# Mask additions in four pieces, maxima and gate spreads in bf16, in an eight-core decoder kernel

**Trace summary.** How to read it: one execution, slowest core, us unless ns; L and a number is a source line. 1 busy time by engine, 2 the same in 40 slices (tenths; PEclk the granted TensorE clock), 3 DMA queues, 4 the chain that set the end, 5 groups by cost and what they waited for, 6 DMA issues and landing times. The chain is left out here.

```text
span 489.7 us, 9138 instructions; the slowest of 8 cores (484.4 to 489.7 us)
## 1 busy us (share of the span) xinstructions
PE 450.0 (92%) x3081; PEld 292.6 (60%) x3081; DVE 327.2 (67%) x703; ACT 257.3 (53%) x512; POOL 192.1 (39%) x390
## 2 busy tenths in 40 slices
PE   9699977999999979987789989999999999997996
PEld 8366664899999868977553333333333333334785
DVE  5578927999899626625577776676776767664532
ACT  4889830444443526635455656776576555553321
POOL 1074500877777431322284994332232322330100
PEclk9889999999999998999789989999999999999999
DMA  6850012333100029524500027550050000000800
GB/s 138 285 156 2 0 43 73 109 111 108 37 1 1 1 45 294 122 79 119 129 17 1 0 68 161 137 127 1 1 127 2 2 0 1 2 1 0 260 1 9
DMA packets 20808, 33.95 MB, mean 69 GB/s; under 512 B 4985, under 2 KB 12590, under 8 KB 20762
## 3 DMA queue, kind: packets, MB, share of 16 engines
q1 hardware_dynamic: 20362, 32.53, 24.8%
q0 software_dynamic: 400, 0.84, 0.9%
HBM read 20.63 MB, written 0.11 MB: 42 GB/s over the span
## 5 line engine op out<-in xcount | busy, mean ns | idle before, releaser
L2142 DVE TENSOR_TENSOR cross_top<-cross_a_ps,cross_top 125x448 f32<-125x448 f32 x154 | 88.8, 619 | 53.1 <-PE cross_a_ps L1803 53.1
L2000 ACT ACTIVATE cross_p<-cross_s_ps 125x896 f32<-125x896 f32 x96 | 87.6, 914 | 59.6 <-PE cross_s_ps L1855 59.4
L1511 POOL TENSOR_TENSOR cross_ring<-cross_ring,cross_shift 125x224 f32<-125x224 f32 x87 | 63.8, 769 | 29.2 <-ACT cross_shift L1485 18.5
L2081 POOL COPY cross_v<-all_v 125x64 f32<-125x64 f32 x96 | 22.7, 239 | 98.0 <-PE cross_o_ps L1875 96.4
L1453 PE MATMUL cross_o_ps<-cross_ctx_n,cross_ring 125*112 125x129 f32 x384 | 57.1, 276 | 0.7 <-ACT cross_ring L1496 0.7
L1875 PE MATMUL cross_o_ps<-cross_p,cross_v 125*20 125x224 f32 x768 | 55.7, 362 | 1.0 <-ACT cross_p L2000 1.0
L1453 PEld LDWEIGHTS cross_o_ps<-cross_ctx_n,cross_ring 125*112 125x112 f32 x384 | 52.2, 176 | 3.7 <-ACT cross_ring L1496 1.4
L1803 PE MATMUL cross_a_ps<-cross_s_y,keys_k_y 128*128 128x448 bf16 x186 | 51.4, 354 | 2.9 <-DVE cross_top L2142 1.3
L1855 PE MATMUL cross_s_ps<-cross_s_x,all_k_both 128*128 128x448 bf16 x192 | 53.8, 362 | 0.0
L1418 PE MATMUL cross_s_ps<-cross_q,context_ctx_t 128*125 128x224 f32 x192 | 51.4, 358 | 1.5 <-PEq L31 1.5
L1855 PE MATMUL cross_s_ps<-cross_s_y,keys_k_y 128*128 128x448 bf16 x192 | 52.4, 355 | 0.0
(11 more groups left out here) (367 smaller groups left out, 794.7 us busy)
## 6 DMA issues: line engine op xcount, KB each, us to landing
experts_w<-in_L_ffn_W SPq DMA_DIRECT2D x8, 512.0 KB, 10.9
cross_ctx_n<-in_ctx_n SPq DMA_DIRECT2D x4, 750.0 KB
all_k_both<-keys_k_hi SPq DMA_DIRECT2D x32, 93.8 KB
all_k_both<-keys_k_mid SPq DMA_DIRECT2D x32, 93.8 KB
cross_mask<-in_mask SPq DMA_DIRECT2D x4, 656.2 KB
keys_k_y<-all_hidden SPq DMA_DIRECT2D x4, 656.2 KB
context_ctx_t<-in_ctx_t SPq DMA_DIRECT2D x3, 750.0 KB, 10.4
experts_gu<-in_L_ffn_gate_up_w SPq DMA_DIRECT2D x4, 512.0 KB
```

The lines of the kernel that those rows point to most:

```text
L1511: nc.gpsimd.tensor_tensor(ring[:, m % RING, :], ring[:, m % RING, :], shift[m // KT % 2][:, :], ALU.add).then_inc(shifted_p, 1)
L2000: nc.scalar.activation(p[m % NP][:, :, :], s_ps[0:KP, 2 * (m % 2):2 * (m % 2) + 2, 0:GQ], ACT.Exp)\
L2081: nc.gpsimd.tensor_copy(v_1[:, m % NV, :, 0:DH].rearrange("p (k h) c -> p k h c", k=2), keys.v[:, b, 2 * t:2 * t + 2, 32 * g:32 * g + 32] ...
L2142: nc.vector.tensor_tensor(top[n % 2][:, k, :], bank, top[n % 2][:, k, :], ALU.max)\
```

**Starting point.**

| | us |
|---|---|
| device time, median of 3 runs (lowest to highest) | 491.96 (491.18 to 495.2) |
| profiled execution: its own time / span of the slowest core | 491.36 / 489.7 |
| spans of the 8 cores | 484.4 to 489.7 |
| busy: TensorE matmul / weight load | 450.0 / 292.6 |
| busy: VectorE / ScalarE / GpSimd | 327.2 / 257.3 / 192.1 |
| TensorE busy of 310 to 370 us / of 370 to 430 us | 60.00 / 60.00 |
| granted TensorE clock, 290 to 296 us (1.00 is 2.4 GHz) | 0.72 |
| undisturbed merge of the maxima on VectorE (L2146) | 0.62 |
| eight clock-keeping instructions (four matmuls) after the first row (L83) | 2.08 |
| each of the four splits of the first row on VectorE (L2159 to L2165) | 0.16 to 0.18 |

**Computes.**

```python
# six residual stages; the change acts in the last two
x = x + mamba(layernorm(x)); x = x + xattn0(layernorm(x), ctx); x = x + gelu_moe(layernorm(x)); x = x + gru(layernorm(x))
# second cross attention: 32 heads of 4, 56 queries, 1500 keys
scores = einsum('bqhd,bkhd->bhqk', qp, kp) / sqrt(4)
mask = key_padding_mask[:, None, None, :] | attn_mask[None, None, :, :]
attn = softmax(where(mask, -1e9, scores), axis=-1)
x = x + einsum('bhqk,bkhd->bqhd', attn, vp).reshape(B, 56, 128) @ Wo + bo
# last expert layer: 8 experts, 2 of them per token
probs = clip(e / (sum(e) + 1e-8), 1e-8, 1); dense_gate = top-2 of probs, others 0
for eid in range(8):
    xe = xf * dense_gate[:, eid:eid+1]
    gate, up = split(xe @ gate_up_w[eid].T); out += (silu(gate) * up) @ down_w[eid].T
```

**Change tried.** GpSimd's mask additions for the batch entries 2 and 3 are cut into four pieces each, put at eight steps of its loop. The running maxima are kept as bf16, transposed as bf16 and reduced to one bf16 row; the three-way split of that row (VectorE for the first, GpSimd for the others) and four clock-keeping matmuls after the first row are left out. The constant rows of the keys' second side become one load of 8 rows instead of loads of 3 and 5, with the mask rows moved from 3 to 8. In the last expert stage the gates are split by VectorE into three bf16 parts (rows 0, 32 and 64 of a 96-row operand), so that transposes and spreads are bf16 matmuls. Index changes that follow from the moved rows and semaphore declarations are cut.

```diff
         dw = r.sb("dw", [128, E, J, D])
-        gate_t = r.sb("gate_t", [E, NTOK])
-        pick = r.sb("pick", [E, E, 128])
+        gate_t = r.sb("gate_t", [96, NTOK], BF16)
+        pick = r.sb("pick", [96, E, 128], BF16)
+        parts, rest = r.sb("parts", [TT, NT, 96], BF16), r.sb("rest", [TT, NT, E])
+        turner = r.sb("turner", [TT, TT], BF16)
...
+                pool.wait_ge(router.ordered, 2)
+                nc.gpsimd.memset(parts[:, :, :], 0.0).then_inc(zeroed, 1)
+                nc.gpsimd.tensor_copy(turner[:, :], ident[0:TT, 0:TT]).then_inc(zeroed, 1)
                 nc.gpsimd.memset(pick[:, :, :], 1.0).then_inc(picked, 1)
-                pool.wait_ge(picked, 1)
-                nc.gpsimd.affine_select(out=pick[:, :, :], in_=pick[:, :, :], compare_op=ALU.is_equal, fill=0.0,
-                                        base=0, pattern=[[-1, E], [0, 128]], channel_multiplier=1)\
-                    .then_inc(picked, 1)
+                for k in range(3):
+                    pool.wait_ge(picked, k + 1)
+                    rows = pick[32 * k:32 * k + 32, :, :]
+                    nc.gpsimd.affine_select(out=rows, in_=rows, compare_op=ALU.is_equal, fill=0.0,
+                                            base=0, pattern=[[-1, E], [0, 128]], channel_multiplier=1)\
+                        .then_inc(picked, 1)
...
                 router.tensor(pe, xn, wr, logit_ps)
-                norm.keep_clock(y_ps, 17)
-                router.turn(pe, ident, turned_ps)
+                norm.keep_clock(y_ps, 19)
+                pe.wait_ge(zeroed, 2)
+                pe.wait_ge(split, 4)
+                for t in range(NT):
+                    mm = nc.tensor.matmul(turned_ps[0:96, TT * t:TT * t + TT], parts[:, t, :], turner[:, :],
+                                          start=True, stop=True)
+                mm.then_inc(turned, 1)
...
                 nc.scalar.preload_act_table_set("silu_and_others")
-                act.wait_ge(router.turned, 1)
-                nc.scalar.activation(gate_t[:, :], turned_ps[0:E, 0:NTOK], ACT.Copy).then_inc(gates_copied, 1)
+                act.wait_ge(turned, 1)
+                nc.scalar.activation(gate_t[:, :], turned_ps[0:96, 0:NTOK], ACT.Copy).then_inc(gates_copied, 1)
...
                 router.vector(dve, logit_ps)
+                dve.wait_ge(router.gates, 1)
+                dve.wait_ge(zeroed, 1)
+                p = router.p
+                nc.vector.tensor_copy(parts[:, :, 0:E], p[:, :, :]).then_inc(split, 1)
+                dve.wait_ge(split, 1)
+                nc.vector.tensor_tensor(rest[:, :, :], p[:, :, :], parts[:, :, 0:E], ALU.subtract).then_inc(split, 1)
+                dve.wait_ge(split, 2)
+                nc.vector.tensor_copy(parts[:, :, 32:32 + E], rest[:, :, :]).then_inc(split, 1)
+                dve.wait_ge(split, 3)
+                nc.vector.tensor_tensor(parts[:, :, 64:64 + E], rest[:, :, :], parts[:, :, 32:32 + E], ALU.subtract)\
+                    .then_inc(split, 1)
...
     ALONE = 6
+    AHEAD = 64 - S
+    HIDE_PARTS = 4
...
-    def hide_alone(self, pool, b):
-        self.nc.gpsimd.tensor_tensor(self.hidden[:, b, :], self.hidden[:, b, :], self.attn_mask[:, :], ALU.add)\
+    def hide_alone(self, pool, b, part):
+        n = S2 // self.HIDE_PARTS
+        at = slice(n * part, n * part + n)
+        self.nc.gpsimd.tensor_tensor(self.hidden[:, b, at], self.hidden[:, b, at], self.attn_mask[:, at], ALU.add)\
...
         sp.wait_ge(self.keys.k_alone, 4 * NKC)
-        sp.wait_ge(self.keys.hid_alone, 1)
+        sp.wait_ge(self.keys.hid_alone, self.keys.HIDE_PARTS)
...
         s_y = [r.sb(f"s_y{i}", [128, G, HG, S], BF16) for i in range(3)]
-        zero, turner = r.sb("zero", [1, 1], BF16), r.sb("turner", [HP, HP], BF16)
+        zero, turner = r.sb("zero", [1, 1], BF16), r.sb("turner", [128, 128], BF16)
...
         keys.rest_alone = w_rep[:, :, :, :].rearrange("p g k c -> p (g k c)")[:, 0:KC]
-        top = [r.sb(f"top{i}", [KP, 2, GQ]) for i in range(2)]
-        rows, row_rest = r.sb("rows", [HP, 4]), r.sb("row_rest", [HP, 4])
-        row = r.sb("row", [HP, 4, 3], BF16)
+        top = [r.sb(f"top{i}", [KP, 2, GQ], BF16) for i in range(2)]
+        row = r.sb("row", [HP, 4], BF16)
...
         o_ps, den_ps = r.ps("o", [128, 512]), r.ps("den", [128, 512])
+        turned_ps = den_ps[:, :].bitcast(BF16)
...
                   13: (16, 17), 14: (17, 18), 15: (18, 20), 16: (20, 22), 17: (22, 24)}
+        HIDES = {18: (2, 0), 19: (2, 1), 21: (2, 2), 22: (2, 3), 23: (3, 0), 24: (3, 1), 25: (3, 2), 27: (3, 3)}
...
                 laid.fourth(sp)
-                sp.wait_ge(keys.hid_alone, 2)
+                sp.wait_ge(keys.hid_alone, 2 * keys.HIDE_PARTS)
...
                         pe.wait_ge(q_left, G)
+                        pe.wait_ge(ones_set, 3)
...
                     for q in range(4):
-                        mm = nc.tensor.transpose(den_ps[0:HP, 128 * q:128 * q + KP], top[n % 2][:, 0, HP * q:HP * q + HP],
-                                                 ident[0:KP, 0:KP])
+                        mm = nc.tensor.transpose(turned_ps[0:HP, 128 * q:128 * q + KP], top[n % 2][:, 0, HP * q:HP * q + HP],
+                                                 turner[0:KP, 0:KP])
...
-                    if n == 0:
-                        pe.wait_ge(ones_set, 3)
-                    pe.wait_ge(row_split, 4 * n + 4)
+                    pe.wait_ge(row_max, n + 1)
                     for q in range(4):
-                        mm = nc.tensor.matmul(den_ps[0:3, HP * q:HP * q + HP], row[:, q, :], turner[:, :],
+                        mm = nc.tensor.matmul(den_ps[0:1, HP * q:HP * q + HP], row[:, q:q + 1], turner[0:HP, 0:HP],
...
                         lay_row(0)
-                        norm.keep_clock(s_ps[:, 0, :], 4)
...
                     b, g = divmod(n, G)
-                    nc.scalar.activation(s_y[b % 3][0:3, g, :, :], den_ps[0:3, 0:GQ].rearrange("p (h s) -> p h s", s=S),
+                    nc.scalar.activation(s_y[b % 3][0:1, g, :, :], den_ps[0:1, 0:GQ].rearrange("p (h s) -> p h s", s=S),
...
                 nc.gpsimd.memset(v_1[:, :, :, :], 1.0).then_inc(ones_set, 1)
-                nc.gpsimd.tensor_copy(turner[:, :], ident[0:HP, 0:HP]).then_inc(ones_set, 1)
+                nc.gpsimd.tensor_copy(turner[:, :], ident[:, :]).then_inc(ones_set, 1)
...
-                def split_row(n):
-                    pool.wait_ge(row_max, n + 1)
-                    pool.wait_ge(row_ready, n)
-                    nc.gpsimd.tensor_copy(row[:, :, 0], rows[:, :]).then_inc(row_split, 1)
-                    pool.wait_ge(row_split, 4 * n + 1)
-                    nc.gpsimd.tensor_tensor(row_rest[:, :], rows[:, :], row[:, :, 0], ALU.subtract).then_inc(row_split, 1)
-                    pool.wait_ge(row_split, 4 * n + 2)
-                    nc.gpsimd.tensor_copy(row[:, :, 1], row_rest[:, :]).then_inc(row_split, 1)
-                    pool.wait_ge(row_split, 4 * n + 3)
-                    nc.gpsimd.tensor_tensor(row[:, :, 2], row_rest[:, :], row[:, :, 1], ALU.subtract)\
-                        .then_inc(row_split, 1)
...
-                        pool.wait_ge(row_split, 4)
-                    if m > 2 and reducing(m - 4) is not None:
-                        split_row(reducing(m - 4))
+                        pool.wait_ge(row_max, 1)
...
                         keys.alone(pool, keys.ALONE + k // 4, k % 4)
...
                         laid.end_x(pool, 1)
-                        keys.hide_alone(pool, 2)
-                    elif m == 21:
-                        keys.hide_alone(pool, 3)
+                    if m in HIDES:
+                        keys.hide_alone(pool, *HIDES[m])
...
                     if n:
-                        dve.wait_ge(row_split, 4 * n)
-                    nc.vector.tensor_reduce(rows[:, :], den_ps[0:HP, :].rearrange("p (q k) -> p q k", q=4)[:, :, 0:KP],
+                        dve.wait_ge(row_ready, n)
+                    nc.vector.tensor_reduce(row[:, :], turned_ps[0:HP, 0:512].rearrange("p (q k) -> p q k", q=4)[:, :, 0:KP],
                                             AX.X, ALU.max, negate=True).then_inc(row_max, 1)
-                def split_first_row():
-                    dve.wait_ge(row_max, 1)
-                    nc.vector.tensor_copy(row[:, :, 0], rows[:, :]).then_inc(row_split, 1)
-                    dve.wait_ge(row_split, 1)
-                    nc.vector.tensor_tensor(row_rest[:, :], rows[:, :], row[:, :, 0], ALU.subtract).then_inc(row_split, 1)
-                    dve.wait_ge(row_split, 2)
-                    nc.vector.tensor_copy(row[:, :, 1], row_rest[:, :]).then_inc(row_split, 1)
-                    dve.wait_ge(row_split, 3)
-                    nc.vector.tensor_tensor(row[:, :, 2], row_rest[:, :], row[:, :, 1], ALU.subtract)\
-                        .then_inc(row_split, 1)
```

(38 more changed lines are left out.)

**After the run.** New time over old: 0.9665, so faster.

The changed kernel takes 476.08 us (median of 4 runs, 475.44 to 477.58) against 491.96 us before; the ratio is 0.9665, with a 95% interval of 0.9605 to 0.9726.

The account below looks back on a forecast made before the run. The prediction took TensorE to pace the second cross attention, busy without a pause from 316 to 430 us. Terms of 3.9, 4.3, 2.5 and 1.7 us made 12.4, less one for overlap: 480.6 us, range 477 to 485.5.

Parts of the forecast that it names:

- the steady units: Second cross attention, 15 turns: bf16 transposes fall from 0.64 to 0.36 us, shorter merge trims a little; 4.3 us less.
- an early unit: Second cross attention: dropping GpSimd's 1 us split in six steps, called worth little outside its busy stretch before 290 us.
- the stall: Near 290 us: mask additions in pieces and a bf16 merge end 2.4 us idle and 1.5 us slow work; 3.9 less.
- the first row: Second cross attention's start: four vector operations of about 0.2 us and 2.08 us of clock-keeping matmuls go; 2.5 us less.
- the last stage: Last expert stage: bf16 gate spreads, 0.57 to about 0.2 us, save 2.5 us, splitting costs 0.8; 1.7 us less.
- The one microsecond taken back for overlap: Whole sum: one us taken off the 12.4 us of gains for terms that overlap.
- The opposite case: Mask pieces hold VectorE in eight places at 0.75 us, TensorE at half clock through first units; gains eaten, 497 us.

**Why the prediction was right in direction and too small.**

The main cause is the bf16 maxima with one row that needs no split: with them alone the median core took 476.3 us instead of 487.1, 10.8 of the whole change's 14.2 us. By the changed stages alone, as profiled, it is 9.2 (mean of four undisturbed cores) of 12.2 us. With that row but float32 maxima the kernel gained 3.4 us, so most of it comes with the type of the maxima: their merge and their transposes.

The mask pieces alone gave 4.0 us and the bf16 gates alone 2.7. The three add up to 17.5 and not 14.2, for two reasons. Pieces and maxima shorten the same two units: alone the pieces took 3.0 us off them (mean of the cores), on top of the maxima 1.6. And every comparison with the kernel before holds some 1.5 to 1.9 us from outside the changed stages (see the last but one paragraph of this section), which the sum counts three times.

**The sum: near, by errors that offset each other.** The forecast was terms of 12.4 us, less one for overlap, so 11.4 us and a time of 480.6. The two changed stages shortened by 12.2 us (mean of eight cores, profiled executions: cross attention 217.3 to 206.3, last expert stage 37.6 to 36.4). Against the terms, the steady units gave 1.5 us more, and an early unit that was put at nothing gave 0.6; the stall gave 0.6 less, the first row 1.2 less and the last stage 0.5 less. The one microsecond taken back for overlap had no counterpart. That the terms nearly met the measured sum is in part luck. The time itself fell by 15.9 us, to just below the predicted range, and what exceeds the 12.2 lies in stages that the change leaves alone or in how far the slowest core was behind the others.

**The stall near 290 us, predicted 3.9 us: right on the cores where the clock fell, and not due to the pieces alone.** The prediction said that a whole mask addition of 3.0 us held VectorE's merge, that TensorE then idled 2.4 us and ran at half clock. On core 7 the two units shortened by 4.6 us, 3.8 beyond the steady gain; the mean over the eight cores is 3.3. On three of eight cores the kernel before never fell to half clock in the second of them (11.49 us, like a steady unit), and there the stall was 2.4 us. Merely dropping the row splits, with whole additions and float32 maxima, took the first of the two from 13.92 to 13.00 us, and no core was at half clock in the next (11.49 us); with bf16 maxima and whole additions the stall was down to 12.76 - 11.10 = 1.7 us. What holds VectorE is GpSimd's running operation: a float32 merge took 3.05 us where it began 0.44 us after the 3.01 us addition, 2.14 us where it began 1.37 us after, and 0.62 alone; a bf16 merge took 2.12 us where it began 1.16 us after, and 0.39 alone. The Trainium skill (SBUF — State Buffer, Who interferes with whom) states that a VectorE instruction with two SBUF inputs contends with a GpSimd instruction that reads SBUF, and that the port pair they share is locked exclusively; by that rule the merge waits until the addition ends, and the trace agrees: before, the addition ended at 290.67 and the merge at 291.15 us; with the bf16 merge beside a whole addition the two ended at 281.56 and 281.82.

**Steady units, predicted 0.3 us on 15, measured 0.39: the term that was sized too small.** The step said that four bf16 transposes cost 0.36 us instead of 0.64 and that the shorter merge trims a little, which left next to nothing for the merge. Start to start, the transposes took 304.76 - 304.19 = 0.57 us before and 305.51 - 305.19 = 0.32 after, so 0.25; the merge, 0.62 to 0.39 us, took 0.14 more off the time between the last score matmuls and the transposes. Over 15 units that is 5.8 us and not 4.3. With one row without a split but float32 maxima the units stayed at 11.49 us, so the split was not in it. The merge and the first operation behind the transposes, before (transposes at 304.19) and after (transposes at 305.19), core 7:
```profile
303.51 0.62 DVE L2146 TENSOR_TENSOR cross_top<-cross_top 125x448 f32<-125x448 f32 x1
304.76 0.58 PE L1875 MATMUL cross_o_ps<-cross_p,cross_v 125*20 125x224 f32 x8
```
```profile
304.65 0.39 DVE L2156 TENSOR_TENSOR cross_top<-cross_top 125x448 bf16<-125x448 bf16 x1
305.51 0.58 PE L1902 MATMUL cross_o_ps<-cross_p,cross_v 125*20 125x224 f32 x8
```

**The early units, not in the sum.** The prediction called GpSimd's split of 1 us worth little outside its busy stretch and gave nothing for that stretch. There the second unit's merge took 1.31 us beside GpSimd's key splits; the unit fell from 12.18 to 11.61 us with the row splits gone, and to 11.16 with the maxima in bf16, 0.6 us more than a steady unit gained. That was a term put at nothing.

**The first row, predicted 2.5 us: measured 1.3.** From the first transposes to the second the cores' mean went from 13.4 to 12.3 us, and 0.25 us came ahead of them. The step read 2.08 us for the clock-keeping matmuls at the half clock of core 7; on a core at full clock they took 1.16, and the stretch gave 12.45 - 11.18 = 1.27 us. Of the 0.8 us of the four splits only 0.36 came out there (first transposes to row, 2.56 us on core 0 before and 2.20 on core 3 after), as TensorE still has the clock-keeping matmuls ahead of the row to finish. On six of the eight cores TensorE falls to half clock here (stretches of 12.1 to 13.8 us), as it did on five before. The matmuls left out did not prevent that: put back, they made the mean stretch 13.9 us, with seven cores at half clock.

**The last expert stage, predicted 1.7 us: 1.9 on core 7, 1.2 on average, by two errors that offset each other.** The step was that a spread falls from 0.57 us to 0.2, 2.5 us in all, less 0.8 for four splitting operations. An expert fell by 0.66 us (3.04 to 2.38): the spread fell by 0.47 us, from 0.57 to 0.10, and not by 0.37, and the down projection's products behind it shortened too, from 0.95 to 0.77 us. On the chain that ended last, before and after (core 7):
```profile
469.46 0.57 PE experts_gate_ps L436 x2
470.03 0.95 PE experts_y_ps L457 x4
```
```profile
455.58 0.10 PE experts_gate_ps L449
455.68 0.77 PE experts_y_ps L470 x4
```
That and the first spreads are some 4.3 us (1.8 net and the 2.5 that follow). And 2.5 us came back before the gates: 0.84 for the splits, 1.1 for two normalising operations on VectorE beside GpSimd's three selections of 3.43 us, the rest at half clock around the variance matmul. These are the lines before:
```profile
455.15 0.45 DVE L110 SCALAR_TENSOR_TENSOR experts_xn<-experts_xn,all_gamma,all_inv 128x224 f32<-128x224 f32 x1 [1.64 <-ACT all_inv L94]
455.64 0.34 DVE L493 TENSOR_SCALAR experts_xn<-experts_xn,all_beta 128x224 f32<-128x224 f32 x1
```
They became 0.87 and 1.05 us. The prediction left out that the selections would hold VectorE. On three of the eight cores (0, 3 and 6) TensorE, after that wait, was at half clock while it ran the clock-keeping matmuls ahead of the gates, and the stage took 37.0 to 37.8 us instead of 35.8 to 35.9.

**What is not the change's.** The first expert stage took 36.8 to 38.8 us on the eight cores before (mean 37.9) and 35.4 after. Its code hardly changed, and with pieces alone or gates alone, where it is untouched, all undisturbed cores but one (38.0 us, with a spell of half clock) took 35.4 or 35.5 as well. In the profiled execution of before all eight cores ran at a granted clock of 0.81 for 8 to 15 us there, and two of them at half clock for some 3 us, as core 1 shows for the 0.81 (start:end, then busy us of each engine, granted clock, DMA share, GB/s), first before, then with pieces alone:
```profile
194.00:206.00 12.00, 12.00 (x76) 11.79 (x75) 6.31 (x14) 7.37 (x16) 3.76 (x4) 0.81 0.56 122
```
```profile
194.00:206.00 12.00, 12.00 (x90) 11.96 (x89) 8.91 (x19) 7.34 (x18) 4.53 (x4) 1.00 0.56 124
```
So 2.5 us of the difference between the two profiled executions (mean of eight cores) is that execution's clock; the other unchanged stages took 1.0 us more after. The 0.81 is the level that the Trainium skill (TensorE: Matmul & The Clock Gate, Part 1) gives for a peak-current limit (13/16 of full clock) that takes a whole die; no run here shows its trigger, and in this case the level also came on two cores of a die (2 and 3, with pieces alone) while the other two (0 and 1) were spared. Compared with the kernel before, the changed kernel and each of the six variants measured gained 1.5 to 1.9 us more by median core span than the second cross attention and the last expert stage together had shortened in the profiled executions. That this excess is nearly the same whatever was changed points to the kernel before and not to a part of the change; whether its other executions ran the first expert stage at 0.81 too stays open.

**The opposite case** (eight pieces each holding VectorE, and half clock through the first units, 497 us) did not come: after the first unit's no merge took over 0.52 us on any core, and every core's units took 11.0 to 11.2 us from the second on.

**What to carry to other kernels.**

Where a small VectorE operation on the critical path runs beside long GpSimd operations, price it by what is left of the longest of them, and ask of each new GpSimd operation whom it will hold, not only when it is done. Two cures of one wait don't add: the pieces took 3.0 us off two units alone, but 1.6 together with the cheaper type. Before a difference of two profiles is put down to a change, look at the stages that it leaves alone: here they held 1.5 of 13.7 us. Read a stage's cost on several cores, since a term taken at the slowest core's half clock (2.08 us for matmuls that take 1.16 elsewhere) is not the term of the others.

**What the runs showed of the hardware.**

- Four transposes of 125 x 112 took 0.57 us start to start in float32 and 0.32 in bf16; a merge of 125 x 448 between SBUF tensors 0.62 and 0.39 us. The same maximum with one input in PSUM stayed at 0.62 us whatever the other input's type.
- A GpSimd selection of 32 x 1024 bf16 took 1.14 us, as long as one of 8 x 1024 float32 (1.09), and while three of them ran, a VectorE operation of 0.34 us with a single SBUF tensor took 1.05.
- Besides half clock the records show a level of 0.81: for 8 to 15 us from about 193 us on all cores in the profile of before, and from 193 to 353 us, but for spells of half clock, on a core of mean clock 0.92 with pieces alone; units of 11.49 us took 13.38 there.
